# Output stage reordered two tiles ahead, weight split moved into attention, and a shorter token sort

## The edit

In the output stage the high half of Wo is made by ACT at the end of the last attention step but one, and the low half by DVE in the last; the two lie in memory that is free by then. The context is split two tiles ahead in place of one, and the orders of ACT and DVE within a step change. The last four tiles' router is done tile by tile. In the sort the count of tiles of an expert comes from an addition and a shift, the first steps wait for fewer constants, one product goes from DVE to ACT, and the steps for the weights' addresses come after the token numbers. The load of the shared expert's input and of three matrices waits until two slots' rows have been turned.

```diff
@@ attention, ACT (end of step n)
+                if n == ATT - 2:
+                    a.wait_ge(s.wo_in, 16)
+                    nc.scalar.copy(m.wo_h[:], m.wo_raw[:]).then_inc(s.wo_h, 1)
@@ attention, DVE (step n)
                 if n:
                     normalize(n - 1)
+                if n == ATT - 1:
+                    v.wait_ge(s.wo_h, 1)
+                    v.wait_ge(s.scoresT, (ATT - BUF + 2) * RB)
+                    nc.vector.tensor_tensor(m.wo_l[:], m.wo_raw[:], m.wo_h[:], ALU.subtract).then_inc(s.wo_l, 1)
@@ output stage, ACT
             context_high(0)
-            a.wait_ge(s.wo_in, 16)
-            nc.scalar.copy(wh[:], w_raw[:]).then_inc(s.wo_h, 1)
-            a.wait_ge(s.router_in, 16)
-            nc.scalar.copy(gh[:], g_raw[:]).then_inc(s.router_h, 1)
+            context_high(1)
             for n in range(STEPS):
-                if n + 1 < NT:
-                    context_high(n + 1)
-                if n >= 7 and (n - 7) % TPB == 0:
-                    logits_up((n - 7) // TPB)
+                if routed(n, 7) is not None:
+                    logits_up(routed(n, 7))
+                if n + 2 < NT:
+                    context_high(n + 2)
+                if n == 1:
+                    a.wait_ge(s.router_in, 16)
+                    nc.scalar.copy(gh[:], g_raw[:]).then_inc(s.router_h, 1)
+                if n < NT:
+                    deviation(n, 0, s.b1_moments, s.b1_dev)
                 if 0 <= n - 1 < NT:
                     deviation(n - 1, 1, s.b2_moments, s.b2_dev)
-                if 0 <= n - 2 < NT:
-                    norm_high(n - 2)
                 if n < NT:
-                    deviation(n, 0, s.b1_moments, s.b1_dev)
                     apply_product(n)
+                if routed(n, 8) is not None:
+                    logits_across(routed(n, 8))
+                if 0 <= n - 1 < NT:
+                    norm_high(n - 1)
@@ output stage, DVE
-            v.wait_ge(s.wo_h, 1)
-            nc.vector.tensor_tensor(wl[:], w_raw[:], wh[:], ALU.subtract).then_inc(s.wo_l, 1)
             context_low(0)
+            context_low(1)
             for n in range(STEPS):
-                if 0 <= n - 1 < NT:
-                    x_moments(n - 1)
-                if n + 1 < NT:
-                    context_low(n + 1)
-                if 0 <= n - 1 < NT:
-                    x_norm(n - 1)
                 if n < NT:
                     product_moments(n)
                 if 0 <= n - 2 < NT:
                     norm_low(n - 2)
+                if 0 <= n - 1 < NT:
+                    x_moments(n - 1)
                 if n < NT:
                     product_scale(n)
+                if n + 2 < NT:
+                    context_low(n + 2)
+                if 0 <= n - 1 < NT:
+                    x_norm(n - 1)
...
@@ output stage, PE
+            def router_tile(n):
+                c = n // TPB
+                pe.wait_ge(s.b2_l, n + 1)
+                pe.wait_ge(s.logitsT, c)
+                for k in range(KD):
+                    last = split_product(nc, ps_g[:, tile(n)], gh[:, k, :], gl[:, k, :], xh[:, c % 2, k, tile(n)], xl[:, c % 2, k, tile(n)], k == 0, k == KD - 1)
+                if n % TPB == TPB - 1:
+                    last.then_inc(s.router_done, 1)
...
+                if n == NT:
+                    router_tile(NT - 4)
+                if n == NT + 1:
+                    router_tile(NT - 3)
+                    router_tile(NT - 2)
                 if 0 <= n - 2 < NT:
                     turn_norm(n - 2)
                 if n + 2 < NT:
                     turn_context(n + 2)
...
-            router(NB - 1)
+            router_tile(NT - 1)
             turn_logits(NB - 1)
@@ expert stage, sync queue
+            sp.wait_ge(s.slot_turned, 2)
             for h in range(2):
                 sp.dma_start(m.xc[:, 0, h]..., dram.xnT[h, :, 0]).then_inc(s.xc_in[0], 16)
-            sp.wait_ge(s.slot_token, 1)
             for dst, src in ((m.w1, dram.w1), (m.w2, dram.w2T)):
@@ expert stage, ACT
+            a.wait_ge(s.numbers, 6)
+            a.wait_ge(s.in_tile, 1)
+            nc.scalar.activation(tokens[:, :, 1, :], in_tile, ACT.Copy, scale=row[:, 0:1]).then_inc(s.token_rows, 1)
@@ expert stage, DVE
-            v.wait_ge(s.numbers, 9)
+            v.wait_ge(s.numbers, 1)
...
-            nc.vector.tensor_tensor(count[:], start[:, 1:NE + 1], start[:, 0:NE], ALU.subtract)
+            nc.vector.scalar_tensor_tensor(out=count[:], in0=start[:, 1:NE + 1], scalar=float(P - 1), in1=start[:, 0:NE], op0=ALU.add, op1=ALU.subtract)
-            nc.vector.tensor_tensor(over, count[:]..., full[:]..., ALU.is_gt)
+            nc.vector.tensor_single_scalar(count[:], count[:], 7, ALU.logical_shift_right)
-            nc.vector.tensor_reduce(tiles[:], over, AX_X, ALU.add)
+            nc.vector.tensor_copy(tiles[:], count[:])
...
-            nc.vector.tensor_scalar(tokens[:, :, 1, :], in_tile, row[:, 0:1], None, ALU.mult)
...
+            (found, slot_token: as before, now ahead of reached, expert_of, weight_at)
```

More of the change, by code:

```diff
@@ L43 @@
 SBUF_END = 229344
+WO_H_AT = 160672
 S_STEPS = NB * NSH
@@ L149, in front_phase @@
         sb = lambda n, shape, dt=F32: ctx.enter_context(nc.sbuf_tensor(n, shape, dt))
+        m.wo_l = nc.alloc_sbuf_tensor_at("wo_l", [P, KD, D], F32R, offset=nc.sbuf_base)
+        m.wo_l_at = nc.sbuf_base
         qs = [sb(f"q_stack{i}", [KM, G, T], BF16) for i in range(BUF)]
@@ L157, in front_phase @@
         rden = [sb(f"rden{i}", [P, TPB, G]) for i in range(2)]
-        assert nc.sbuf_base <= EXPERTS_AT + LATE * 4
+        assert nc.sbuf_base <= WO_H_AT
+        ctx.enter_context(nc.sbuf_tensor("to_early_experts", [P, (EXPERTS_AT + LATE * 4 - nc.sbuf_base) // 4], F32))
         wh, wl = sb("qkv_wh", [P, KD, QKV], F32R), sb("qkv_wl", [P, KD, QKV], F32R)
@@ L706, in output_phase @@
         ps = lambda n, shape: ctx.enter_context(nc.psum_tensor(n, shape, F32))
-        w_raw, g_raw = m.wo_raw, m.router_raw
-        wh, wl = sb("wo_h", [P, KD, D], F32R), sb("wo_l", [P, KD, D], F32R)
+        g_raw, wh, wl = m.router_raw, m.wo_h, m.wo_l
+        ch, cl = sb("ctx_h", [P, TPB, KD, P], F32R), sb("ctx_l", [P, TPB, KD, P], F32R)
+        assert nc.sbuf_base == m.wo_l_at
+        sb("wo_l_here", [P, KD, D], F32R)
         gh, gl = sb("router_h", [P, KD, P], F32R), sb("router_l", [P, KD, P], F32R)
-        ch, cl = sb("ctx_h", [P, TPB, KD, P], F32R), sb("ctx_l", [P, TPB, KD, P], F32R)
         xh, xl = sb("o_xh", [P, 2, KD, T], F32R), sb("o_xl", [P, 2, KD, T], F32R)
@@ L726, in output_phase, with routed @@
         STEPS = NT + 2
+        def routed(n, offset):
+            c, rest = divmod(n - offset, TPB)
+            return c if rest == 0 and 0 <= c < NB - 1 else None
         @block.sync
@@ L731, in _ @@
                 sp.sem_clear(old)
-            sp.wait_ge(s.wo_l, 1)
             sp.dma_start(m.first_g.rearrange("p (k n) -> p k n", k=KD), dram.moe_gate_up[0].rearrange("(k p) n -> p k n", p=P)).then_inc(s.g_in[0], 16)
@@ L789, in _ @@
             context_high(0)
-            a.wait_ge(s.wo_in, 16)
-            nc.scalar.copy(wh[:], w_raw[:]).then_inc(s.wo_h, 1)
-            a.wait_ge(s.router_in, 16)
-            nc.scalar.copy(gh[:], g_raw[:]).then_inc(s.router_h, 1)
+            context_high(1)
             for n in range(STEPS):
-                if n + 1 < NT:
-                    context_high(n + 1)
-                if n >= 7 and (n - 7) % TPB == 0:
-                    logits_up((n - 7) // TPB)
+                if routed(n, 7) is not None:
[7 more added lines that the diff above has]
+                    deviation(n, 0, s.b1_moments, s.b1_dev)
                 if 0 <= n - 1 < NT:
                     deviation(n - 1, 1, s.b2_moments, s.b2_dev)
-                if 0 <= n - 2 < NT:
-                    norm_high(n - 2)
                 if n < NT:
-                    deviation(n, 0, s.b1_moments, s.b1_dev)
                     apply_product(n)
-                if n >= 7 and (n - 7) % TPB == 0:
-                    logits_across((n - 7) // TPB)
+                if routed(n, 8) is not None:
+                    logits_across(routed(n, 8))
+                if 0 <= n - 1 < NT:
+                    norm_high(n - 1)
             logits_up(NB - 1)
@@ L859, in top_two @@
                 nc.vector.tensor_copy(m.top_at[:, here, :], best_at[:, here, 0:2]).then_inc(s.top_at, 1)
-            v.wait_ge(s.wo_h, 1)
-            nc.vector.tensor_tensor(wl[:], w_raw[:], wh[:], ALU.subtract).then_inc(s.wo_l, 1)
             context_low(0)
-            v.wait_ge(s.router_h, 1)
-            nc.vector.tensor_tensor(gl[:], g_raw[:], gh[:], ALU.subtract).then_inc(s.router_l, 1)
+            context_low(1)
             for n in range(STEPS):
-                if 0 <= n - 1 < NT:
-                    x_moments(n - 1)
-                if n + 1 < NT:
-                    context_low(n + 1)
-                if 0 <= n - 1 < NT:
-                    x_norm(n - 1)
                 if n < NT:
@@ L876, in _ @@
```

(75 more changed lines are left out.)

## The program it belongs to

```python
x = x + ln(attention(ln(x)))       # 32 heads, 8 KV heads, causal; context @ Wo.T
x = x + ln(moe(ln(x)))             # router: 16 experts, top 2, inner size 128; and a shared expert of 512
x = x + ln(gelu(ln(x) @ attn))     # attn = (w2 @ w1).T * sparse_mask, plus b2
x = x + ln(lora_ffn(ln(x)))        # hidden size 1376, rank 16

# moe:
logits = x2 @ gate_w.T
topk_vals, topk_idx = top_k(softmax(logits), 2)      # weights normed to sum 1
out_e = (silu(g) * u) @ w_down[e].T                  # for each expert e
moe_out = sum over the two experts, weighted, plus the shared expert
```

## Baseline

| what | value |
|---|---|
| median of three runs | 1405.78 us (1402.86 to 1407.99) |
| the profiled execution | 1404.39 us, span 1402.7 us |
| mean granted TensorE clock | 0.957 of full speed |
| busy: PE, DVE, ACT, POOL | 88%, 59%, 45%, 22% of the span |
| attention's last instruction ends, by the timeline | 455.0 us |
| output stage, first to last product with Wo | 462.1 to 556.3 us |
| sort, first step to the slots' token numbers | 575.1 to 595.7 us |
| first slot's rows are turned | 604.3 us |

### Its profile

One profiled execution on the slowest core, in us unless ns is written; L12 is line 12 of the kernel. 1 busy time (PEld: TensorE's weight loads), 2 busy tenths in 40 slices (PEclk: granted clock), 3 DMA queues, 4 the chain that ended last, 5 costly groups with the idle time before them and its releaser, 6 DMA issues. The chain is left out here.

```text
span 1402.7 us, 19910 instructions
## 1 busy us (share of the span) xinstructions
PE 1236.8 (88%) x6983; PEld 884.9 (63%) x6983; DVE 832.4 (59%) x1637; ACT 635.3 (45%) x1173; POOL 302.7 (22%) x329
## 2 busy tenths in 40 slices
PE   5489999999898686379999899998999999899997
PEld 4355555555353565256666487876887787787886
DVE  5577777777684566612222446467767847746544
ACT  2236556565566343123333234465454645636433
POOL 3313233232222122022221104014011402301100
PEclk9789999999999899579999999999999999999999
DMA  4231312312342042754444645235534412232241
GB/s 167 84 87 44 112 30 69 86 44 84 116 147 90 23 161 110 288 193 149 149 149 134 205 153 172 103 107 188 171 121 151 136 72 97 83 116 70 88 143 38
DMA packets 89553, 165.88 MB, mean 118 GB/s; under 512 B 10672, under 2 KB 51152, under 8 KB 87152
## 3 DMA queue, kind: packets, MB, share of 16 engines
q1 hardware_dynamic: 83136, 143.90, 30.2%
q0 software_dynamic: 6320, 20.71, 5.1%
HBM read 117.13 MB, written 47.19 MB: 117 GB/s over the span
## 5 line engine op out<-in xcount | busy, mean ns | idle before, releaser
L436 DVE TENSOR_REDUCE row_max<-ps_banks 128x1 f32<-128x512 f32 (+3 forms) x352 | 214.5, 637 | 74.2 <-PE ps_banks L588 72.2
L315 ACT ACTIVATE weightsT<-ps_banks 128x512 f32<-128x512 f32 (+1 forms) x352 | 183.0, 563 | 122.2 <-PE ps_banks L606 120.6
L587 PE MATMUL ps_banks<-k_stack,q_stack 96*128 96x256 bf16 (+3 forms) x512 | 141.5, 311 | 17.9 <-DMA k_stack<-k_stack 17.1
L606 PE MATMUL ps_banks<-q_stack,k_stack 98*128 98x256 bf16 (+3 forms) x512 | 128.9, 303 | 12.2 <-DMA q_stack<-maxT 8.8
L244 POOL TENSOR_SCALAR_AFFINE_SELECT weightsT<-weightsT 128x512 f32<-128x512 f32 x128 | 80.0, 638 | 232.5 <-ACT weightsT L315 232.5
L78 PE MATMUL ps_gate<-xc,gate_up_h 128*128 128x512 f32 x240 | 96.7, 403 | 12.4 <-DVE gate_up_l L1533 6.3
L1493 ACT CAST act_h<-act 128x512 fp32r<-128x512 f32 x60 | 37.1, 619 | 150.7 <-DVE act L1649 150.7
L588 PE MATMUL ps_banks<-causal,ident 128*128 128x128 bf16 x512 | 102.0, 225 | 0.0
L1173 PE MATMUL slot_ps_g<-experts,slot_xT 128*128 x376 | 95.3, 397 | 7.4 <-ACT slot_xT L1035 1.3
L78 PE MATMUL ps_up<-xc,gate_up_h 128*128 128x512 f32 x240 | 95.9, 399 | 1.7 <-DVE act L1649 1.7
L616 PE MATMUL ps_banks<-weightsT,v_pad 128*32 128x512 f32 (+3 forms) x1024 | 95.8, 446 | 1.2 <-POOL weightsT L244 1.2
(11 more groups left out here) (249 smaller groups left out, 2616.0 us busy)
## 6 DMA issues: line engine op xcount, KB each, us to landing
slot_y<-slot_y SPq DMA_DIRECT2D x47, 256.0 KB, 2.8
raw_g<-folded_g SPq DMA_DIRECT2D x17, 512.0 KB, 3.2
xc<-xnT SPq DMA_DIRECT2D x8, 1024.0 KB, 9.1
wo_raw<-folded_g SPq DMA_DIRECT2D x16, 512.0 KB, 3.3
experts<-in_experts SPq DMA_DIRECT2D x10, 756.0 KB, 4.2
q_parts<-qkT_parts SPq DMA_DIRECT2D x48, 128.0 KB
q_stack<-q_parts SPq DMA_DIRECT2D x32, 192.0 KB
experts<-in_experts SPq DMA_DIRECT2D x2, 2364.0 KB, 10.7
```

Source lines behind the costliest of these rows:

```text
L315: nc.scalar.activation(weights(n, j)[:, hs[0]:hs[-1] + 1, 0:w], scoreT_bank(n, r)[:, 0:len(hs) * w].rearrange("p (h n) -> p h n", n=w), AC ...
L436: nc.vector.tensor_reduce(row_max[n % 2][:, at:at + (len(hs) - 1) * TPB + 1:TPB], score_bank(n, k)[:, 0:len(hs) * w].rearrange("p (h n) -> ...
L587: nc.tensor.matmul(out[:, o * w:(o + 1) * w], qs[n % BUF][0:KS, h, i * P:(i + 1) * P], ks[n % BUF][0:KS, 0:w], start=True, stop=False)
L606: last = nc.tensor.matmul(scoreT_bank(n, r)[:, o * w:(o + 1) * w], ks[n % BUF][0:KM, j * P:(j + 1) * P], qs[n % BUF][0:KM, h, j * P:T], st ...
```

## Expected

It took a ring to pace the output stage, one DVE chain the sort, and PE the expert stage. Savings of 13 + 2 + 2 + 4.3 + 3 = 24.3 us gave 1381.5 us, range 1373 to 1391.

## Measured

The kernel now needs 1.1% less time.

The kernel takes 1392.73 us after the change (median of six runs, 1387.01 to 1396.9) and 1405.16 us before it (six runs): ratio 0.9888, 95% interval 0.9865 to 0.991. It is faster by 12.4 us where 24.3 were forecast. The median is 1.7 us over the upper end of the range, though that end, 1391 us, lies within the interval (about 1386 to 1392.5 us). The profiled execution has a span of 1391.2 us, against 1402.7.

A forecast was written before the change was run, and what follows sets the result against it.

The forecast's parts named there:

- The step that failed: Expert stage: claimed to be PE's (TensorE's) and to keep its length, so no term in the sum.
- the way to a time of 1411 us: Expert stage: 5 MB of loads ahead of the slots' stores stall it, POOL/DVE port takes loop's gain; slower, chance 0.02.
- The loop of the output stage: Output stage: a tile goes from 6.0 to an estimated 5.1 us; sixteen tiles save 13 us.
- a ring of product, addition on POOL and next context: Output stage: shift, ACT's 0.78 us, POOL's 1.29 us addition, context's low half set the pace; would no longer hold PE.
- The interference: Output stage: POOL's addition falls beside DVE's normalization, the reason given for estimating 5.1 us a tile.
- The casts moved into attention: Opening casts, 1.90 and 2.29 us, leave the way to first product, some 4 us; ACT pays back about 2; net 2.
- The router by tiles: Last router: shortens 5.5 us at half clock, a quarter of the columns each; counted as 2 us.
- The sort: Sort, one chain on DVE: constants, shift, row product to ACT and later tile addresses save 4.3 us together.
- The start: Start of the sort: no longer waits for the last constant, saving 1.3 of 2.14 us.
- The first gather: First gather: lands 8.4 us after issue beside 3 MB of weights, later ones 3.8; holding loads back saves 3 us.
- The last stage: Stage after the expert stage: no change forecast, no term in the sum.
- The sum of the terms up to the first slot: Output stage to first gather: 13 + 2 + 2 + 4.3 + 3 = 24.3 us, all on the path.

## Looking back

### Why the prediction was wrong in size, point by point

The kernel became 12.4 us faster, chiefly because the reordered loop of the output stage won 18.1 us. With the other gains it was 25.8 us ahead when the first slot's rows were turned, and then it lost 9.6 us in the expert stage and, in the profiled execution, 4.6 in the last.

**The step that failed, and the main cause of the shortfall: five loads in front of the slots' stores cost 9.6 us.** Forecast was that the expert stage is TensorE's and keeps its length. It did not: from the first slot's rows turned to the last down product it went from 169.8 to 179.4 us. The change holds 5 MB of loads back until two slots' rows are turned; then they stand in the sync engine's queue ahead of the first store. VectorE waited 10.7 us for that store's buffer, and since it works in order, the next slot's multiplication waited behind it and TensorE idled 7.45 us, then ran at half clock. With the same loads at much the same moment on ACT's queue the first store landed 6.8 us after its issue and not 16.1, the longest wait was 1.9 us, the stage 172.1 us and the kernel 1386.75 us. With the loads in their old place there was no wait, the stage was 169.3 us and the kernel took 1387.09 us. With only the casts of Wo put back, so with the loads still in front, the wait came again, 11.6 us, and the stage took 180.5 us. The kernel times alone would not settle it, as their intervals overlap that of the change; the stage and the wait do. The prediction had named this queue, but only as the way to a time of 1411 us, and had taken none of it into the sum. The Trainium skill (DMA: Bandwidth & Descriptors, Queues, rings and completion order) says that the sync engine and ACT each have a row of rings of their own and that a DMA engine takes the descriptors of a ring in order and goes round between rows; the trace agrees, with 16.1 against 6.8 us to the first store's landing, and with 2.8 at the median of all stores in the stretch: the other queue's loads still take their turn. The same page (Issuing engines are not separate DMA queues) says that starting DMAs from several engines saves only the time to start them; here it brought a store 9.3 us sooner and cut the wait by 8.8 us, and the measurement decides.

**The loop of the output stage: right in mechanism, too small in size.** Forecast was that a ring of product, addition on POOL and next context no longer holds TensorE, and that a tile takes 5.1 us, since POOL's addition would get in the way of VectorE; 13 us for sixteen tiles. (From the 6.0 us a tile that it read, sixteen times 0.9 would be 14.4; the 13 fits the 5.9 us a tile between the first and the last product.) The ring fell: VectorE's 2.22 us of waiting for POOL are gone, and TensorE, which from 486 to 534 us had waited 9.0 us for the context's low half, no longer waits for it. A tile takes 4.75 us (461.95 to 538.04 us, sixteen tiles), and the term is 18.1 us. The interference went the other way than forecast: the normalization stayed at 0.55 us in all sixteen tiles, and POOL's addition went from about 1.28 us to 1.49 to 1.52 in the thirteen that met it. That the new order is what freed the ring is read from these waits; no run puts the loop's old order back alone.

**The casts moved into attention: 2 us forecast, none found.** ACT's 1.90 us cast was counted once as a delay of attention. It cost 3.8 us, since TensorE waited for ACT, and the granted clock then fell: mean 0.67 of full speed from 449 to 459 us, where it was 0.79. Eight products that took 1.07 us took 1.94. With the casts alone put back, the clock of that stretch was 0.84, attention ended 3.7 us earlier, the first product began 0.3 us later, and the kernel took 1390.23 us. Counted from the same products ahead of either cast, the first product with Wo comes 22.66 us later with the casts at the head of the output stage, in both executions, and 22.73, 23.98 and 23.99 with the casts in attention.

**The router by tiles: 2 us forecast, a loss of 0.7.** From the moments of the last product to the last top two it is 17.3 us after and 16.6 before. The last router did become shorter, from 5.5 to 2.9 us, but a product of 128 columns starts 0.21 us after the one before it at half clock, where one of 512 columns takes 0.43: half and not a quarter. And the router of the last tile but one, which stands ahead of it, holds back the last turn on TensorE by 1.6 us. The new order of VectorE's steps makes another 1.7: from the moments of the last product to the end of the last normalization it is 7.66 us, where it was 5.95.

**The sort: 4.3 us forecast, 3.7 found.** The way from the last top two to the token numbers went from 22.7 to 19.0 us. The shift, the row product on ACT and the later tile addresses gave the 1.0 us each that was forecast. The start gave 0.6 in place of 1.3: VectorE's first step no longer waits for the last constant, but POOL begins the first one only 1.3 us after the last top two, where it was 0.6.

**The first gather: 3 us forecast, 4.4 found.** With no loads beside it, it took 3.95 us in place of 8.4; with the loads back in their old place 8.0, and with the loads late but on ACT's queue 3.9. This gain and the stall of the stores have the same cause, and together they were a loss.

**The last stage: no change forecast, 4.6 us lost in the profiled execution.** Its code is the same. It took 624.2 us before and 628.8 after. The time missing to full clock, each stretch of 31 us times one less its granted clock and summed over twenty of them, is 7.8 us before and 12.4 after, and the difference is the loss. With the loads on the other queue the stage took 626.4 us at 10.5 us missing, with the loads in their old place 627.9 at 11.8, with the casts put back 625.7 at 8.4: the stage's length goes with its clock, as the length less the missing time is 615.9 to 617.3 us in all five. Whether the change brings the dips or executions differ in them by chance stays open: six runs of the same changed kernel go from 1387.0 us at a mean clock of 0.961 to 1396.9 at 0.950.

The sum of the terms up to the first slot was 24.3 us and is 25.8 by the landmarks. That the two are so near is in part luck, as the loop gave 5.1 us and the gather 1.4 more than forecast, and the casts, the router and the sort 5.1 less. The step that failed is the one that left the expert stage alone: held to keep its length, it took 9.6 us more.

### What to carry to other kernels

A load that is held back to clear the way for one transfer lands in front of another: look in the same queue for the next store, how long the bytes ahead of it take, and how many buffers stand between that store and the engine that needs it. An engine that works in order turns a late buffer into a late everything, so count the slack from its next useful instruction and not from the reader of that buffer. A cast moved onto an engine that TensorE is just waiting for costs its own time and what TensorE then loses in clock.

### What had not been expected of the hardware

- The narrow products of the router, 128 columns in fp32r, follow each other at 0.11 us at full clock and 0.21 at half clock, where 512 columns take 0.23 and 0.43. The timeline of the kernel after, full clock first:

```profile
540.03 0.27 PE L79 MATMUL o_ps_g<-o_xh,router_h 128*128 128x128 f32 x1
540.14 0.27 PE L80 MATMUL o_ps_g<-o_xl,router_h 128*128 128x128 f32 x1
...
550.47 0.41 PE L79 MATMUL o_ps_g<-o_xh,router_h 128*128 128x128 f32 x1
550.68 0.41 PE L80 MATMUL o_ps_g<-o_xl,router_h 128*128 128x128 f32 x1
```

- Where VectorE's normalization and POOL's addition met, VectorE kept its 0.55 us and POOL gave way by 0.2 us. In the kernel before it was the other way round: a conversion on VectorE that took 0.17 us elsewhere took 1.26 while POOL was adding. From its timeline:

```profile
541.10 1.27 POOL L750 TENSOR_TENSOR x<-x,acc 128x512 f32<-128x512 f32 x1 [4.74 <-ACT acc L768]
541.14 1.26 DVE L859 CAST top_at<-best_at 128x8 f32<-128x8 uint32 x1
```
